# Products of ones on TensorE around the first input projection of a fused state-space and expert block

### Which function is being tuned?

```python
x = einsum('ed,bld->bel', in_proj_w, hidden)      # first input projection, float32
xc = causal_conv1d(x, conv_w, width=4)            # on VectorE
u = silu(xc + conv_b)
x_dbl = einsum('ke,bel->bkl', x_proj_w, u)        # 48 rows: dt_lo, Bm, Cm
delta = softplus(einsum('er,brl->bel', dt_proj_w, x_dbl[:, :16]) + dt_proj_b)
...                                               # scan over 512 positions, gate, layer norm,
...                                               # router, experts, shared expert
```

### What does the change do?

TensorE runs 40 products of a 128x128 float16 matrix of ones with itself before it waits for the weights of the input projection, and 60 more behind that projection. All go to `ps[1]`, a bank that holds nothing at that time, and nothing reads them. They wait only for the matrix of ones.

```diff
+            def keep_busy(n):
+
+                for _ in range(n):
+                    pe.matmul(ps[1][:, 0:P], ones16[:], ones16[:], start=True, stop=True)
+
+            pe.wait_ge(s["const_dve"], 5)
+            keep_busy(40)
             pe.wait_ge(s["win_in"], 16)
             in_projection(0, range(ET))
+            keep_busy(60)
             pe.wait_ge(s["consts"], NCONST)
             pe.wait_ge(s["const_dve"], 5)
             pe.matmul(ps[0][:, 0:P], ones16[:], tri[:], start=True, stop=True).then_inc(s["row_ids"], 1)
```

### What did one profiled run look like?

How to read it: one execution, slowest core, us unless ns; L and a number is a source line. 1 busy time by engine, 2 the same in 40 slices (tenths; PEclk the granted TensorE clock), 3 DMA queues, 4 the chain that set the end, 5 groups by cost and what they waited for, 6 DMA issues and landing times.

```text
span 1183.0 us, 14072 instructions
## 1 busy us (share of the span) xinstructions
PE 1013.5 (86%) x4508; PEld 499.5 (42%) x4509; DVE 834.0 (70%) x1112; ACT 613.6 (52%) x868; POOL 513.6 (43%) x268
## 2 busy tenths in 40 slices
PE   5466667799999999999999998888998999999960
PEld 1121122444444444444444443443445666666630
DVE  5899998889998779998689999317673222222253
ACT  3654435678764657674748766423363334334320
POOL 0366660477890357893147887101011111111255
PEclk8688888599999799999899999979999999999995
DMA  5455431353331354332335442429444222222358
GB/s 179 144 204 204 166 122 68 119 180 121 131 111 63 118 196 143 134 124 81 109 108 186 136 140 100 176 102 391 157 173 145 83 89 80 80 89 82 99 183 284
DMA packets 56513, 165.55 MB, mean 140 GB/s; under 512 B 7617, under 2 KB 8129, under 8 KB 55441
## 3 DMA queue, kind: packets, MB, share of 16 engines
q1 hardware_dynamic: 48192, 132.96, 32.2%
q0 software_dynamic: 8272, 31.99, 8.3%
HBM read 134.26 MB, written 36.96 MB: 145 GB/s over the span
## 4 chain that ended last, share of the span: by engine, by line
PE 63%; DVE 18%; issue 7%; ACT 6%; DMA 3%; POOL 2%; DVEq 0%; POOLq 0%; SPq 0%; ACTq 0%
PE ps_gu L670 13%; PE acc L802 12%; PE acc L611 11%; PE acc L692 8%; PE ps_gu L827 6%; DVE land L1285 5%; DVE land L1274 4%; PE ps L632 2%; PE ps_gu L580 2%; DVE land L1295 2%; DVE land L1199 2%; DVE w L1295 2%; POOL land L1746 2%; PE ps L790 1%; ACT L1010 1%
## 5 line engine op out<-in xcount | busy, mean ns | idle before, releaser
L1672 POOL TENSOR_TENSOR land<-land 128x1024 f32<-128x1024 f32 x124 | 372.2, 3008 | 209.3 <-DVE land L1259 99.0
L670 PE MATMUL ps_gu<-xh,wup 128*128 128x512 f16 x704 | 219.7, 382 | 16.6 <-ACT mbuf L1010 11.6
L1285 DVE TENSOR_TENSOR_SCAN land<-ps,land 128x512 f32<-128x512 f32 x192 | 223.4, 1203 | 0.4
L611 PE MATMUL acc<-w,ident 128*128 128x512 f32 x384 | 185.3, 606 | 8.6 <-DVE w L1295 8.6
L968 ACT ACTIVATE ps<-land,amat 128x512 f32<-128x512 f32 x192 | 129.7, 688 | 109.1 <-DVE land L1285 108.7
L802 PE MATMUL acc<-land,wup 128*128 x936 | 153.9, 315 | 0.0
L670 PE MATMUL ps_gu<-xl,wup 128*128 128x512 f16 x352 | 134.3, 382 | 0.0
L1295 DVE TENSOR_TENSOR w<-land 128x1024 f32<-128x1024 f32 x96 | 129.6, 1350 | 4.2 <-PE acc L611 2.8
L611 PE MATMUL acc<-land,ident 128*128 128x512 f32 x128 | 80.2, 766 | 60.7 <-DVE land L1295 60.6
L1731 POOL DMA_INDIRECT xst<-x_dram,listed x39 | 38.7, 993 | 199.1 <-PE ps L790 198.5
L670 PEld LDWEIGHTS ps_gu<-xh,wup 128*128 128x128 f16 x704 | 69.1, 98 | 122.4 <-issue 49.0
(11 more groups left out here) (197 smaller groups left out, 1530.7 us busy)
## 6 DMA issues: line engine op xcount, KB each, us to landing
land<-bc_dram SPq DMA_DIRECT2D x32, 1024.0 KB, 5.4
wup<-up_split SPq DMA_DIRECT2D x44, 512.0 KB, 3.3
y_dram<-wdown SPq DMA_DIRECT2D x39, 256.0 KB, 2.0
w<-w_raw SPq DMA_DIRECT2D x11, 768.0 KB, 5.2
wdown<-down_split SPq DMA_DIRECT2D x32, 256.0 KB, 2.7
land<-x_up POOLq DMA_DIRECT2D x10, 704.0 KB, 8.0
y_dram<-w_raw SPq DMA_DIRECT2D x24, 256.0 KB, 3.8
up_split<-wup SPq DMA_DIRECT2D x11, 512.0 KB, 2.7
```

Of the source, the lines that this page charges most:

```text
L611: last = pe.matmul(acc[:, e, :], ident[:], slots[:, e % 2, n, :], start=False, stop=(n == 1 and u >= SL - ET), skip_group_check=True)
L670: last = pe.matmul(bank[:], wup[:, slot, at:at + P], rhs[:, k, :], start=(n == 0), stop=(n == UPS // 2 - 1), skip_group_check=True)
L1285: ve.tensor_tensor_scan(st[:, e % 2, n, :], ps[n], dbu[:, e % 2, n, :], 0.0, ALU.mult, ALU.add).then_inc(s["scan_n"], 1)
L1672: pool.tensor_tensor(dbu[:, e % 2, :, :], du[:, e:e + 1, :].broadcast_to([P, 2, L]), bc[:, t % 2, 0:2, :], ALU.mult).then_inc(s["dbu_ready ...
```

### What were the times without the change?

| what | value |
|---|---|
| median of 3 runs | 1185.25 us |
| profiled execution, its own time | 1184.97 us |
| its span | 1183.0 us |
| TensorE products busy, mean granted clock | 1013.5 us (86%), 0.918 |
| VectorE, ScalarE busy | 834.0 us (70%), 613.6 us (52%) |
| chain that ended last, by engine | PE 63%, DVE 18%, issue 7%, ACT 6%, DMA 3% |
| operand of ones written by VectorE (L1509) | from 1.02 us, 0.17 us long |
| VectorE convolution of batch row 0 | from 10.21 to about 21.5 us |
| ScalarE splitting the first shared weights (L1021, L1022) | 25.32 to about 26.9 us |

### Did it help?

Change in run time: -0.32%.

The kernel with the change took 1183.86 us (median of 17 runs, 1177.36 to 1186.63), the kernel before, measured beside it, 1187.55 us (median of 17 runs, 1178.91 to 1191.2). The ratio is 0.9968 with a 95% interval of 0.9955 to 0.9982, so 2.1 to 5.3 us less, 3.8 us at the centre. The change of 0.32% lies just past the 0.3% within which the prediction put two chances in three, and the interval (0.18% to 0.45%) holds both sides of that mark. The absolute forecast of 1183.2 us stood beside a kernel before that was then 1185.25 us; against the one measured beside the change, the forecast gain of 2.05 us lies just outside the interval, on the small side.

What follows compares the result with a forecast made beforehand. The head was taken as bound by one chain through tile 0, VectorE's convolution and TensorE's second projection; gains of 0.8 to 1.7 us (clock fallen) or near 3.1 us (clock up), weighted about 2 us, gave 1183.2 us, range 1180.3 to 1186.3 us.

Steps and rivals of the forecast that it cites:

- The mechanism of the prediction: Head: one chain ends the first scan's preparation; products raise the clock, so a shorter first tile and second projection both count.
- 1.5 to 2.0 us earlier: First projection, tile 0: with the clock raised by 5.7 us, its copy and the convolution come earlier; 1.6 us taken.
- end at about 5.6 us, just before the context lands: Before the first projection: 40 products start at 1.2 us and last 4.4 us at most.
- The way to a slower kernel: Products ahead cost 0.22 us each, 40 end at 10.0 us, tile 0 late by 2.2 us: 1187.5 us; slower: 0.07.
- the clock has probably just fallen again: Second projection: due at about 21.2 us, 5.2 us after the 60 products end near 16.0; the clock is probably low.
- the earlier start partly lost: Second projection, if the clock fell: more of it runs slowly, and the head gains 0.8 to 1.7 us.
- Weighted, about 2 us: Head's gain weighted over a fallen clock (0.8 to 1.7 us) and one that stayed up (near 3.1 us): 1183.2 us.
- The other case, 3.1 us: Second projection, if the clock stayed up: ScalarE's weight splitting becomes the limit and the gain is near 3.1 us.
- Nothing behind the head changes but by the shift.: Rest of the kernel behind the head: only moves earlier by the head's gain, otherwise unchanged.

Runs made afterwards that it cites:

- the change, second profile: The whole change run once more, no edit, beside the shortened-tile-0 run: median 1184.64 us against 1186.98 us for the kernel before, ratio 0.9988 (0.9967 to 1.0008).
- tile 0 shortened: Kernel before, no products of ones, tile 0 of the first input projection taking one of its two products: 1186.63 us against 1186.98 us, ratio 0.9995 (0.9973 to 1.0018).

### Why was the prediction right, and which term was mis-sized?

The change brought 3.8 us (2.1 to 5.3). The main cause that the runs show is the first tile of the first input projection, and it accounts for 1.7 us of them. Forty products of ones keep TensorE busy from 1.24 to 5.22 us, so that tile 0 runs at 2.4 GHz: its four records take 1.97 us in place of 3.77 us. Everything in the head waits on that tile, and the first scan starts 1.70 us earlier (45.44 us against 47.14 us). With the 40 products alone the kernel was 2.5 us faster (0.2 to 4.7); with the 60 alone it was not measurably faster (2.4 us less to 2.1 us more); with ten ahead tile 0 stayed slow (3.62 us).

The mechanism of the prediction held, but part of the agreement in the number is luck. The forecast of 1183.2 us came within 0.7 us of the measured 1183.86 us because the kernel before took 2.3 us more beside the change (1187.55 us) than in the three runs that the forecast set out from (1185.25 us). The forecast gain was 2.05 us, the measured one 3.8 us.

- **The first copy out of the bank was to come "1.5 to 2.0 us earlier", taken as 1.6.** It came 1.65 us earlier. VectorE convolves without a pause behind it, so the scan inherits all of it; tiles 1 to 3 came earlier too and brought nothing more.
- **The 40 products were to "end at about 5.6 us, just before the context lands".** They ended at 5.22 us in one profile of the change and at 5.59 us in the other. With 140 in place of 60 behind the projection, the 40 ran at the low clock throughout and ended at 5.69 us; the projection started at 5.74 us, with no wait for the context, so they were just short of being late, and tile 0 took 2.14 us. The 60 took 3.51 us, or 0.056 us from start to start without the 0.22 us of the last. The Trainium skill, "TensorE: Matmul & The Clock Gate", "Wait — 56ns, not 53.3ns?", gives a start-to-start time of 106.7 ns at the low clock and 55.6 ns at the high one for such a product. The traces agree: 0.106 us in the run whose 40 stayed at the low clock, 0.056 us for the 60, and a mean between the two where the clock rose among the 40.
- **The way to a slower kernel: products that cost 0.22 us each, as a single one does.** It did not happen. One record lasts 219 ns at the high clock and 314 ns at the low one, but they overlap and follow each other by 0.056 and 0.106 us.
- **Before the second projection, "the clock has probably just fallen again".** In one profile of the change it fell at 21.6 us, 0.4 us after the projection had begun, and in the other by 19 us, with the same pause of 4.9 us. What counts is how long the projection runs at the low clock. It takes 3.6 us with none of it (140 products behind); with 3.4, 3.55 and 4.5 us at 0.50 it took 5.3 us (the change), 5.4 us (before) and 5.8 us (the change, second profile), so 3.6 us and half of the low stretch. The prediction had the earlier start partly lost, since more of the projection would run slowly. That was so in the second profile only; in the first the clock also came back 1.4 us earlier, at 25.0 us in place of 26.5 us.
- **"Weighted, about 2 us": the mis-sized term.** The sum gave 0.4 us to a second projection that might stay fast. It gave 0.06 us in the first profile and cost about 0.45 us in the second, so the head's gain was 1.7 and 1.1 us, inside the 0.8 to 1.7 us named for a fallen clock. This error goes the other way from that of the total, where the forecast was too small. The other case, 3.1 us, was sized right but needs more products: with 140 behind in place of 60, TensorE paused for 0.43 us, the clock stayed at 1.00, the projection took 3.6 us, and the scan started 3.1 us earlier.
- **"Nothing behind the head changes but by the shift."** Through the first batch row's scan this holds to a tenth of a microsecond: its last scan of this form starts at 167.0 us against 168.7 us.

The scan operations of batch row 0, before and after (count, durations ns, first and last start us), show that:

```profile
L1274 DVE TENSOR_TENSOR_SCAN land<-ps,land x16: 2275/2278/2290, 47.1 to 168.7; 128x1024 f32<-128x1024 f32 x16
```

```profile
L1282 DVE TENSOR_TENSOR_SCAN land<-ps,land x16: 2274/2279/2290, 45.4 to 167.0; 128x1024 f32<-128x1024 f32 x16
```

Behind it, single executions differ by more than the change is worth. In the eight profiles of this case the time from the first scan to the end, and the mean granted clock, were:

| kernel | first scan at, us | from there to the end, us | clock |
|---|---|---|---|
| 40 ahead, 140 behind | 44.0 | 1132.3 | 0.923 |
| the change, second profile | 46.0 | 1135.6 | 0.918 |
| before | 47.1 | 1135.9 | 0.918 |
| 40 ahead alone | 45.7 | 1136.0 | 0.919 |
| 10 ahead alone | 47.4 | 1136.1 | 0.921 |
| the change, first profile | 45.4 | 1139.4 | 0.915 |
| 60 behind alone | 46.9 | 1139.6 | 0.918 |
| tile 0 shortened | 46.2 | 1147.0 | 0.912 |

The stretch goes roughly with the mean granted clock, shortest at 0.923 and longest at 0.912, and not with what the head did. The first profile of the change has the earlier head and the longer remainder by 3.5 us, hence its long total.

What stays open: 17 runs gave 3.8 us (2.1 to 5.3), more than the 1.7 us of the head; 12 further runs of the same kernel gave 1.4 us (3.9 less to 0.9 more). Neither profile of the change shows a remainder more than 0.3 us shorter than before, so 2 us of the first figure may be scatter. Over all 29 runs of the change the mean lies 2.5 us below that of the runs beside them (3.2 us in the 17, 1.5 us in the 12), which is nearer to the head's gain. That it was scatter was not shown, and a small gain behind the head is not ruled out.

### What carries over to other kernels?

Where a chain starts on a product that waits for its first load, idle TensorE time before that load can be filled with products that nothing reads. Here 40 of them, ending up to 1.0 us before the load, paid; ten, ending 3.7 us before it, did not. They cost nothing seen while they ended before the load, and were worth only what the first tile in the chain gave up. Their number wants some slack: the same 40 raised the clock before tile 0 in three profiles and not quite in a fourth. Filling part of a later pause was worth next to nothing here: 60 products that left 4.9 us idle did not save the second projection, and in the head 140 that left 0.4 us did. A gain of 2 us in 1185 is read from the moments in the head of a trace and not from one total, when single totals scatter by 10 us.

### What did the runs show of the hardware that was not expected?

- The granted clock in the profile reads 1.00 from the very start, also where records show the low clock: before the change, in the stretch below, TensorE's float32 records followed each other by 0.86 us, and by 0.43 us from 9.8 us on. At the start of a program the clock is to be read from the durations.

```profile
7.00:8.00 1.00, 1.00 (x2) 0.37 (x2) 0.00 (x0) 0.00 (x0) 0.00 (x0) 1.00 0.31 72
```

- The same pause lets the clock fall at different moments: after 4.89 us of idle it was still at 1.00 in one execution of the change and had been at 0.50 for over 2 us in another.
- The same products let it rise at different moments too: by the spacing of the 40, at about 4.6 us in one profile, at about 5.3 us in another, and not before the projection began at 5.74 us in a third.
- The context's load ended later in some runs than in others, so that the first projection started between 5.71 and 6.31 us. That alone moves the head by up to 0.6 us, a third of the gain.
